# Two fused AdaLN feed-forward layers on one core: quantising the next group's y inside VectorE's conv loop instead of behind it

**Profiler page.** The page is one execution under the profiler, slowest core; times in us unless marked ns, Lnnn a source line. Parts: engine busy times, 40 slices in busy tenths (PEclk is TensorE's granted clock), DMA queues, the critical chain, the costliest instruction groups (busy, mean ns, idle before and its releaser), DMA issues. The chain is left out here.

```text
span 443.6 us, 6268 instructions
## 1 busy us (share of the span) xinstructions
PE 370.6 (84%) x1914; PEld 307.3 (69%) x1914; DVE 326.4 (74%) x614; ACT 288.7 (65%) x410; POOL 151.4 (34%) x160
## 2 busy tenths in 40 slices
PE   2446996996686989898989898989898969888996
PEld 1445885965664878687868786878687748677785
DVE  2867789777976898689868986897689758764452
ACT  1423761567389956995699569956995699475620
POOL 2441690044003811391139113911371146031011
PEclk9967998698598999899989998999899989997999
DMA  6981000480000000300020002000100000010011
GB/s 205 436 315 50 0 0 1 142 285 0 1 1 1 1 1 1 96 1 1 10 85 0 0 4 90 0 0 16 33 0 1 23 25 3 0 49 0 0 49 47
DMA packets 13416, 21.92 MB, mean 49 GB/s; under 512 B 1744, under 2 KB 10576, under 8 KB 12752
## 3 DMA queue, kind: packets, MB, share of 16 engines
q1 hardware_dynamic: 13392, 21.62, 13.9%
HBM read 17.42 MB, written 4.19 MB: 49 GB/s over the span
## 5 line engine op out<-in xcount | busy, mean ns | idle before, releaser
L1260 PE MATMUL pbank<-wst,gelu 128*128 128x258 f32 x512 | 129.4, 387 | 0.4
L1260 PEld LDWEIGHTS pbank<-wst,gelu 128*128 128x128 f32 x512 | 93.5, 191 | 12.7 <-issue 0.5
L793 DVE SCALAR_TENSOR_TENSOR cv<-hbank,convw_s,cv 128x504 f32<-128x504 f32 x64 | 47.4, 742 | 56.8 <-ACT cv L476 56.7
L483 ACT ACTIVATE hid<-cv 128x512 f32<-128x512 f32 x64 | 75.2, 1174 | 3.5 <-DVE cv L801 3.3
L401 POOL TENSOR_TENSOR rstd<-ln_stat,minus_half 128x1 f32<-128x1 f32 x32 | 23.2, 724 | 133.4 <-DVE ln_stat L892 133.4
L1145 PE MATMUL hbank<-xq_hi,w1q 128*128 128x512 f32 x128 | 48.4, 462 | 18.4 <-DVE cv L801 16.9
L476 ACT ACTIVATE cv<-hbank,convb_s,convw_s 128x512 f32<-128x512 f32 x64 | 49.4, 775 | 12.1 <-PE hbank L1145 12.0
L415 POOL TENSOR_TENSOR square_sum<-square_sum,square 128x512 f32<-128x512 f32 x36 | 46.2, 1283 | 29.4 <-ACT square L507 29.1
L801 DVE SCALAR_TENSOR_TENSOR cv<-hbank,convw_s,cv 128x504 f32<-128x504 f32 x64 | 46.9, 733 | 0.0
L1145 PE MATMUL hbank<-xq_lo,w1q 128*128 128x512 f32 x128 | 44.7, 434 | 0.0
L1104 PE MATMUL gbank<-modw_s,xm 128*128 128x256 f32 x128 | 38.9, 438 | 6.3 <-DVE y L743 6.3
(11 more groups left out here) (140 smaller groups left out, 604.4 us busy)
## 6 DMA issues: line engine op xcount, KB each, us to landing
xt_in<-in_x_t SPq DMA_DIRECT2D x8, 512.0 KB, 5.4
xs<-in_x SPq DMA_DIRECT2D x8, 512.0 KB, 7.9
xs<-in_dec_w SPq DMA_DIRECT2D x1, 3840.0 KB, 15.9
out<-xs SPq DMA_DIRECT2D x7, 512.0 KB, 3.2
hid<-in_w_t SPq DMA_DIRECT2D x2, 1024.0 KB, 9.4
gelu<-in_fc_t SPq DMA_DIRECT2D x1, 1024.0 KB, 18.7
gelu<-in_proj_t SPq DMA_DIRECT2D x1, 1024.0 KB, 20.7
modw_s<-in_mod_w SPq DMA_DIRECT2D x1, 256.0 KB, 2.8
```

What stands on the lines that cost most here:

```text
L483: nc.scalar.activation(hid[:, :, c], cv[:, c % 4, :], ACT.Silu).then_inc(silu_done, 1)
L793: nc.vector.scalar_tensor_tensor(out=o[:, :, 1:SEQ], in0=h[:, :, 0:SEQ - 1], scalar=convw_s[:, c, 0:1], in1=o[:, :, 1:SEQ], op0=ALU.mult, ...
L1260: nc.tensor.matmul(pj[:, 0:C + 2], gelu[:, p, c, t * P:(t + 1) * P], wst[:, c, :], start=(c == 0), stop=(c == HC - 1))
```

**Old kernel.**

| what | value |
|---|---|
| median of 3 runs (lowest to highest) | 447.57 us (446.12 to 447.77) |
| the profiled execution's own time | 445.83 us |
| span of its profile | 443.6 us |
| TensorE matmul / weight load busy | 370.6 us (84%) / 307.3 us (69%) |
| VectorE / ScalarE busy | 326.4 us (74%) / 288.7 us (65%) |
| GpSimd busy | 151.4 us (34%) |

**Task.**

```python
# layer 0: modulated linear, then a quantised FFN with a depthwise conv
styles = cond @ (affine_w * gain).T + affine_b
y = einsum('blc,oc->blo', x * styles[:, None, :], weight) * dcoefs[:, None, :]
y = clip(y + bias, -256, 256)
# bit_linear: act_quant on the input (scale 127 / max|x| per token), ternary weights
h = bit_linear(y, w1)                       # 256 -> 1024
h = silu(depthwise_conv1d(h, conv_w, conv_b))   # three taps along the sequence
x = x + bit_linear(h, w2)                   # 1024 -> 256
# layer 1: linear with a low-rank weight per sequence, then a ternary FFN with layer norm
z = einsum('bsd,bde->bse', x, U @ V) + bias
f = layernorm(gelu(z @ absmean(W_fc).T)) * ln_w + ln_b
x = x + f @ absmean(W_proj).T
```

**Modification.** In steps that have both a group in the conv (`b`) and a next group (`a`), VectorE issues the clip and maximum of y (`clip(a)`) behind the fifth conv chunk, and the scales, rounding and rescaling (`quantise(a)`) behind the sixth, ahead of `residual(d, 0)`. In the step without a group in the conv both stay where they were. The instructions themselves are the same.

```diff
@@ step of VectorE: for c in range(HC) @@
                         demodulate(a, c // 2)
                     if setup == 1 and c == 2:
                         decoder_last()
+                    if b is not None and a is not None and c == 4:
+                        clip(a)
+                    if b is not None and a is not None and c == 5:
+                        quantise(a)
                     if c in (5, 6) and d is not None:
                         residual(d, c - 5)
-                if a is not None:
+                if a is not None and b is None:
                     clip(a)
                     quantise(a)
```

**Forecast.** In a steady step VectorE, TensorE and ScalarE were taken to lean on one chain, from residual to split of z. The sum was 447.6 + 16 - 2 + about 2 = 464 us, range 456 to 471.

**Outcome.** Run time went up by 8.5%.

The changed kernel takes 484.80 us (median of 4 runs, 484.16 to 486.13), the kernel before 447.45 us beside it: a ratio of 1.0845, with a 95% interval of 1.0817 to 1.0874. It is slower, as forecast, by 37.4 us where 16 were expected, and outside the range. The spans of the profiled executions are 482.0 and 443.6 us.

A forecast was written before the change was run, and what follows sets the result against it.

The forecast's parts named there:

- five steady steps: Steps with the full z chain: VectorE's split of z comes 3.2 us later in each of five, 16 us in all.
- a longer pause of TensorE: TensorE's wait in the steady steps: may add a little in each, about 2 us in the sum.
- the first two steps: No z chain, or other VectorE work ahead of it: should gain some 1 us each, -2 us together.
- the chain and where it ends: Late residual delays transposes of x1, low-rank product and z's copy by 4.26 us; VectorE's split of z 3.2 us later.
- the only gate: TensorE's transposes of x1 start just as the second residual ends, so they move from 240.84 to near 245.1.
- the delay of the residual: Second residual on VectorE: late by 5.71 us of moved work less 1.45 us of filled idle time, 4.26 us.
- the ordering term: Moved work ahead of both residuals in VectorE's order: split of z 3.2 us later in a steady step.
- The gain that was hoped for: Idle time filled in the conv loop, 0.94 and 0.51 us: VectorE ends conv plus quantisation about 1.45 us sooner.

**Why the direction was right and the size wrong.**

**The main cause.** The loss comes from the quantisation, 5 us of VectorE's time, standing ahead of work that one chain waits for: residual, TensorE's transposes of x1, ScalarE's copies of them, low-rank product, z, split of z, and everything that VectorE does behind that split. In a steady step the transposes start 5.49 us later than before the change, the split 6.23 us, and a step is 6.57 us longer, five times. With only the clip in the conv loop and the quantisation behind it, the kernel took 442.6 us, 0.9910 of the kernel before (0.9886 to 0.9935); so the quantisation's place is the whole loss of 37 us.

**Where the forecast missed.** It added 16 us for five steady steps, about 2 for a longer pause of TensorE, and took 2 off for the first two steps. In the traces the five steps lost 32.9 us, 14.9 more than the 18 forecast for them, and the first two lost 6.0, 8.0 more than forecast; behind these 0.5 us was won.

**Right: the chain and where it ends.** The forecast said that TensorE starts the transposes just as the second residual ends, that the delay runs through to the split of z, that about 1 us of slack is there, and that nothing behind wins it back. The slack was 1.0 us (z's copy 7.23 later, the split 6.23), and no later row wins anything back.

**Incomplete: the residual was taken for the only gate.** The forecast let the chain start late because TensorE waits for the residual. But ScalarE copies the transposed x1 behind its last SiLU, and that needs the last tap, which stood behind the quantisation too. With both residuals ahead of the quantisation and only the last tap behind it, the transposes were back in place and the kernel still took 483.3 us; with the conv loop untouched and only the residuals behind the quantisation it took 491.1 us. Either gate alone is enough. The forecast's number did not hang on it, but an engineer who had put the residuals first to mend the change would have gained nothing.

**Mis-sized: the delay of the residual, 4.26 us forecast and 5.49 measured.** (All figures of this kind are of one steady step; the five steps' means stand with the sum below.) The forecast took the moved work, 5.71 us, less 1.45 us of idle time that it fills. The quantisation was priced at what it took in its old place, 3.72 us of the 5.71. In the new place it took 4.96, since GpSimd's additions of squares run there: operations on 128x4 elements stretched from 0.44 and 0.22 us to 1.11 and 1.23, and ended within 0.04 us of GpSimd's. With three of the seven additions left out (so that the sum of squares lacked them) the quantisation took 2.92 us, a step was 2.31 us shorter, and the kernel took 473.3 us instead of 484.8. The old place was not free of it either: two of those operations took 0.70 and 0.44 us while GpSimd's additions to x1 ran, and in a place without GpSimd beside them they took 0.16 and 0.17. The Trainium skill, Advanced Engine Details and Errata, § VectorE Performance Modes, notes that VectorE's second SBUF port is shared with GpSimd, so that GpSimd's instructions and VectorE's two-port ones block each other. The trace agrees in the times at which both end; that the port is what they share is the page's word, and neither this nor that VectorE's instructions here are two-port ones is shown by any run.

**Mis-sized: TensorE's pause, "may add a little", about 0.4 us per step; measured 1.86.** The forecast named a longer pause and gave no reason for its size. The pause of 5.66 us was followed by a granted clock of 0.59 in the mean of 4.7 us, against 1.00 around the transposes before the change; the low-rank product started 4.76 us behind the transposes instead of 2.90. With otherwise useless matmuls filling 4.84 us of the pause the clock stayed at 1.00, a step was 2.25 us shorter, and the kernel took 473.4 us. The Trainium skill, TensorE: Matmul & The Clock Gate, § What's actually happening, gives 1.2 GHz as the clock of an idle array and 2.4 GHz as that of a busy one; the trace agrees: 0.59 granted in the mean behind the pause, so mostly the lower level, and 1.00 where the pause was filled.

The three terms close: 3.2 us forecast, 1.23 more for the quantisation, 1.86 for the clock, make 6.3, and the split of z is 6.23 us late in that step. In the mean of the five steps it is 3.2, 1.10 and 2.05, or 6.35, and the split is 6.33 us late. With both extras taken away the kernel took 462.6 us and a step was 2.62 us over the kernel before; the forecast's 3.2, less the 0.8 us by which the quantisation is shorter there than in its old place (2.92 for 3.72), is 2.4. So the ordering term itself was sized about right.

**Wrong sign: the first two steps, forecast at -2 us together, measured at +6.0.** The forecast's reason was that they have no z chain, or other VectorE work ahead of it. But they have a last SiLU. In the first step the hidden maximum, which waits for that SiLU, starts at 72.62 instead of 69.42, and 28 matmuls behind it take 6.07 us instead of 4.53. With only the clip in the loop and the quantisation behind it, the first step took 44.65 us, against 44.08 before and 49.02 with the change, so the quantisation's place costs there too. How its 4.9 us divide between SiLU and clock was not separated; about 1 us of the lateness stood there before the moved work began, and its cause is open. In the second step the other VectorE work did hide most of the delay, but not all: VectorE still waits 3.33 us for z, the split comes 1.04 us later than before, counted from the sixth chunk's first tap, and the step lost 1.1 us.

**The gain that was hoped for.** Filling idle time was to let VectorE end conv and quantisation 1.45 us sooner. In the trace they end 13.33 us behind the sixth chunk's first tap instead of 13.46: only 0.1 us sooner, since the moved work grew by 1.41 us. Behind it VectorE waits 2.49 us for TensorE's projection and 3.90 us for z, so with this order an earlier end would only have lengthened these waits.

**What to carry to other kernels.**

Before work is moved into an engine's idle gaps, list what stands behind it in that engine's order and who waits for that; idle time of 1.45 us takes 1.45 us of work, and the rest delays every waiter (here the clip fitted, the quantisation did not). Follow each waiter's own order too: the next engine may join a second path that the same move delays, and then mending one path gains nothing. And price the moved work by its new neighbours, and the waits it makes by what the waiting engine does afterwards: here these two doubled a 3 us delay.

**What was not expected of the hardware.**

VectorE's scalar operations on 128x4 elements ended only when a running addition of GpSimd did: 0.17 and 0.22 us without such an addition beside them, 1.11 and 1.23 beside additions of 128x512, while reciprocals of the same shape kept to 0.18 us in the same stretch. And a pause of TensorE went on costing when it was over: behind 5.66 us of idling the granted clock was 0.59 in the mean of the next 4.7 us, and the work there took 1.86 us longer.
